# Feed-forward with whole-tile silu and product, and even tiles rounded by VectorE

## What was changed

Silu and product each become one instruction over a tile's 1024 columns, in two adjacent PSUM banks: banks 0 and 1 hold the gate half, banks 2 and 3 the other. The matmuls fill the gate's banks first, and may do so once the silu of the tile before has read them. The buffer of silu's results is 1024 columns wide, twofold, and lies in another region of SBUF. The rounding of even tiles' hidden rows moves from ScalarE to VectorE, between the product and the absmax of the new even tile. Odd tiles stay with ScalarE.

```diff
--- before.py
+++ after.py
@@ -74,7 +74,9 @@
         def sem(name):
             return stack.enter_context(nc.semaphore(name))
 
-        bank = [stack.enter_context(nc.psum_tensor(f"bank{i}", [P, 512], F32)) for i in range(8)]
+        two_banks = [stack.enter_context(nc.psum_tensor(f"two_banks{i}", [P, 1024], F32)) for i in range(2)]
+        bank = [two_banks[i // 2][:, i % 2 * 512:i % 2 * 512 + 512] for i in range(4)]
+        bank += [stack.enter_context(nc.psum_tensor(f"bank{i}", [P, 512], F32)) for i in range(4, 8)]
 
         class Region:
 
@@ -256,7 +258,8 @@
         fu = work_region.take([P, 2, 10, 2])
         fxc = work_region.take([P, 2, 2, H])
         fqT = work_region.take([P, 2, 2, KH, P], BF16)
-        fsg = work_region.take([P, 2, HALF])
+        raw_region.at = 0
+        fsg = raw_region.take([P, 2, F])
         fh = work_region.take([P, 4, F])
         fsq = work_region.take([P, 2, F], BF16)
         fhT = work_region.take([P, 2, F], BF16)
...
@@ -563,7 +567,8 @@
                 link(nc.gpsimd.tensor_tensor(u[:, 6, :], u[:, 1, :], u[:, 5, :], ALU.mult))
                 link(nc.gpsimd.tensor_scalar(u[:, 7, :], u[:, 6, :], LEAST, 1.0 / LEVELS, ALU.max, ALU.mult))
                 link(nc.gpsimd.tensor_tensor(u[:, 6, :], u[:, 7, :], minus_one[:, :], ALU.pow))
-                free(pool, f_hm, 2 * n - 2)
+                for q in range(2):
+                    free(pool, f_hm[q], n - 1)
                 nc.gpsimd.tensor_tensor(u[:, 8, :], u[:, 6, :], u[:, 5, :], ALU.mult).then_inc(f_f2, 1)
                 free(pool, f_o, 2 * n - 2)
                 nc.gpsimd.tensor_tensor(u[:, 9, :], u[:, 7, :], wmean[:, C_W + 2:C_W + 3].to_broadcast([P, 2]),
@@ -948,13 +953,19 @@
 
             def hidden(j):
                 free(dve, f_t3, j - 3)
-                for i in range(2):
-                    dve.wait_ge(f_sg, 2 * j + 1 + i)
-                    nc.vector.tensor_tensor(fh[:, j % 4, i * HALF:(i + 1) * HALF], bank[2 * i + 1][:, :], fsg[:, i, :],
-                                            ALU.mult).then_inc(f_h, 1)
+                dve.wait_ge(f_up, 2 * j + 2)
+                dve.wait_ge(f_sg, j + 1)
+                nc.vector.tensor_tensor(fh[:, j % 4, :], two_banks[1][:, :], fsg[:, j % 2, :],
+                                        ALU.mult).then_inc(f_h, 1)
+
+            def whole_hidden(j):
+                dve.wait_ge(f_f2, 2 * (j // 2) + 1)
+                dve.wait_ge(f_sq, j + 1)
+                nc.vector.tensor_scalar(fh[:, j % 4, :], fh[:, j % 4, :], fu[:, j // 2 % 2, 8, j % 2:j % 2 + 1],
+                                        MAGIC_HALF, ALU.mult, ALU.add).then_inc(f_hm[0], 1)
 
             def hidden_absmax(j):
-                dve.wait_ge(f_h, 2 * j + 2)
+                dve.wait_ge(f_h, j + 1)
                 nc.vector.tensor_reduce(fu[:, j // 2 % 2, 1, j % 2:j % 2 + 1], fh[:, j % 4, :], AX.X, ALU.max,
                                         apply_absolute_value=True).then_inc(f_amax, 1)
 
@@ -978,6 +989,9 @@
                     row_absmax(n + 1)
                 if here is not None:
                     hidden(2 * n)
+                if back is not None:
+                    whole_hidden(2 * back)
+                if here is not None:
                     hidden_absmax(2 * n)
                     hidden(2 * n + 1)
                 if last is not None:
@@ -1218,20 +1232,19 @@
             def gate(j):
                 n, q = j // 2, j % 2
                 act.wait_ge(f_a, n + 1)
-                for i in range(2):
-                    act.wait_ge(f_up, 2 * j + 1 + i)
-                    free(act, f_h, 2 * j - 1 + i)
-                    nc.scalar.activation(fsg[:, i, :], bank[2 * i][:, :], ACT.Silu,
-                                         scale=fx[:, n % 2, 7, q:q + 1]).then_inc(f_sg, 1)
+                act.wait_ge(f_up, 2 * j + 1)
+                free(act, f_h, j - 1)
+                nc.scalar.activation(fsg[:, j % 2, :], two_banks[0][:, :], ACT.Silu,
+                                     scale=fx[:, n % 2, 7, q:q + 1]).then_inc(f_sg, 1)
 
             def whole_hidden(j):
                 act.wait_ge(f_f2, 2 * (j // 2) + 1)
                 act.wait_ge(f_sq, j + 1)
                 nc.scalar.activation(fh[:, j % 4, :], fh[:, j % 4, :], ACT.Identity, bias=magic[:, 2:3],
-                                     scale=fu[:, j // 2 % 2, 8, j % 2:j % 2 + 1]).then_inc(f_hm, 1)
+                                     scale=fu[:, j // 2 % 2, 8, j % 2:j % 2 + 1]).then_inc(f_hm[1], 1)
 
             def squares(j):
-                act.wait_ge(f_h, 2 * j + 2)
+                act.wait_ge(f_h, j + 1)
                 nc.scalar.activation(fsq[:, j % 2, :], fh[:, j % 4, :], ACT.Square,
                                      accum_out=fu[:, j // 2 % 2, 0, j % 2:j % 2 + 1]).then_inc(f_sq, 1)
 
@@ -1256,8 +1269,6 @@
                     hidden_back(2 * last + 1)
                 if here is not None:
                     gate(2 * n + 1)
-                if back is not None:
-                    whole_hidden(2 * back)
                 if here is not None:
                     squares(2 * n)
                 if back is not None:
@@ -1437,17 +1448,17 @@
             def up(j):
                 n, q = j // 2, j % 2
                 pe.wait_ge(f_qT, n + 1)
-                for i in range(2):
-                    free(pe, f_h, 2 * j - 1 + i)
-                    for u in range(2):
+                for u in range(2):
+                    free(pe, (f_sg, f_h)[u], j)
+                    for i in range(2):
                         for k in range(KH):
-                            ins = nc.tensor.matmul(bank[2 * i + u][:, :], fqT[:, n % 2, q, k, :],
+                            ins = nc.tensor.matmul(bank[2 * u + i][:, :], fqT[:, n % 2, q, k, :],
                                                    up_q[u][:, k, i * HALF:(i + 1) * HALF], start=(k == 0),
                                                    stop=(k == KH - 1))
                     ins.then_inc(f_up, 1)
 
             def transpose_hidden(j):
-                pe.wait_ge(f_hm, j + 1)
+                pe.wait_ge(f_hm[j % 2], j // 2 + 1)
                 free(pe, f_hT[j % 2], j // 2)
                 to = bank[5 + j % 2][:, :].bitcast(F16)
                 for k in range(FK):
```

More of the change, by code:

```diff
@@ L310, in decoder_layer @@
                 "wo", "res", "xout"))
-        (f_mean, f_c, f_far, f_f1, f_a, f_qm, f_t1, f_qT, f_up, f_sg, f_h, f_sq, f_amax, f_f2, f_hm, f_t3,
+        (f_mean, f_c, f_far, f_f1, f_a, f_qm, f_t1, f_qT, f_up, f_sg, f_h, f_sq, f_amax, f_f2, f_t3,
          f_down, f_o) = (
             sem("f_" + n) for n in (
-                "mean", "c", "far", "f1", "a", "qm", "t1", "qT", "up", "sg", "h", "sq", "amax", "f2", "hm", "t3",
+                "mean", "c", "far", "f1", "a", "qm", "t1", "qT", "up", "sg", "h", "sq", "amax", "f2", "t3",
                 "down", "o"))
         f_hT = [sem("f_hT_even"), sem("f_hT_odd")]
+        f_hm = [sem("f_hm_even"), sem("f_hm_odd")]
         const_ffn = sem("const_ffn")
```

## The computation

```python
def rmsnorm(x):
    return x * jax.lax.rsqrt(jnp.mean(x * x, axis=-1, keepdims=True) + 1e-06)

def activation_quant(x):
    scale = 127.0 / jnp.clip(jnp.max(jnp.abs(x), axis=-1, keepdims=True), EPS, None)
    return jnp.clip(jnp.round(x * scale), -128, 127) / scale

def weight_quant(w):
    scale = 1.0 / jnp.clip(jnp.mean(jnp.abs(w)), EPS, None)
    return jnp.clip(jnp.round(w * scale), -1, 1) / scale

def bitlinear(x, w):
    xn = rmsnorm(x)
    xq = xn + jax.lax.stop_gradient(activation_quant(xn) - xn)
    wq = w + jax.lax.stop_gradient(weight_quant(w) - w)
    return jnp.einsum('bsi,oi->bso', xq, wq)

h = jax.nn.silu(bitlinear(x, w1)) * bitlinear(x, w2)   # 1024 hidden columns
return bitlinear(h, w3)                                # x is layernorm(x), 256 columns
...
x = x + ffn(layernorm(x))
```

## The kernel as it stood

| | us |
|---|---|
| median of 3 runs | 332.61 (332.1 to 338.09) |
| the profiled execution | 332.37 |
| its span | 330.1 |
| VectorE busy | 235.3 (71%) |
| ScalarE busy | 211.8 (64%) |
| TensorE matmul busy | 203.4 (62%) |
| GpSimd busy | 145.4 (44%) |

### One profiled run, no edit

One profiled execution on the slowest core, in us unless ns is written; L12 is line 12 of the kernel. 1 busy time (PEld: TensorE's weight loads), 2 busy tenths in 40 slices (PEclk: granted clock), 3 DMA queues, 4 the chain that ended last, 5 costly groups with the idle time before them and its releaser, 6 DMA issues. The chain is left out here.

```text
span 330.1 us, 4201 instructions
## 1 busy us (share of the span) xinstructions
PE 203.4 (62%) x1106; PEld 120.0 (36%) x1106; DVE 235.3 (71%) x659; ACT 211.8 (64%) x458; POOL 145.4 (44%) x263
## 2 busy tenths in 40 slices
PE   0950444355557425675994978853765877777953
PEld 0210433233434203443752654531221444443532
DVE  4569677989887645668889899654276888888442
ACT  1478769887888614486365557410254999799773
POOL 5640276001111176865574322035318677768330
PEclk9995555557776755599596767765575999799779
DMA  6999789700033132344642500000000010000011
GB/s 170 359 344 321 160 222 280 242 0 0 3 103 131 66 96 72 99 85 68 93 61 56 76 2 1 0 0 2 1 0 0 17 34 33 17 33 33 16 34 48
DMA packets 24776, 27.87 MB, mean 84 GB/s; under 512 B 3889, under 2 KB 21809, under 8 KB 24753
## 3 DMA queue, kind: packets, MB, share of 16 engines
q1 hardware_dynamic: 22640, 21.81, 22.3%
q0 software_dynamic: 2112, 5.79, 9.2%
HBM read 21.79 MB, written 5.80 MB: 84 GB/s over the span
## 5 line engine op out<-in xcount | busy, mean ns | idle before, releaser
L1444 PE MATMUL bank<-row_region,work_region 128*128 128x512 bf16 x128 | 37.5, 446 | 7.3 <-DVE work_region L953 5.1
L515 POOL DMA_INDIRECT raw_region<-expert_rows,tok_slot x32 | 31.4, 981 | 16.7 <-issue 8.2
L1354 PE MATMUL bank<-ident,work_region 128*128 128x128 f32 x56 | 15.2, 448 | 29.1 <-ACT work_region L1121 29.1
L1224 ACT ACTIVATE work_region<-bank,work_region 128x512 f32<-128x512 f32 x32 | 21.9, 687 | 14.2 <-PE bank L1444 8.9
L953 DVE TENSOR_TENSOR work_region<-bank,work_region 128x512 f32<-128x512 f32 x32 | 21.9, 690 | 11.8 <-ACT work_region L1224 10.9
L505 POOL TENSOR_TENSOR m<-m,minus_half 128x4 f32<-128x4 f32 x7 | 7.8, 1108 | 47.6 <-DVE m L905 47.5
L1444 PEld LDWEIGHTS bank<-row_region,work_region 128*128 128x128 bf16 x128 | 13.1, 110 | 27.6 <-issue 15.4
L1473 PE MATMUL bank<-row_region,work_region 128*128 128x256 bf16 x128 | 19.1, 299 | 5.8 <-DVE work_region L964 3.4
L499 POOL DMA_INDIRECT work_region<-centred_rows,slot_tok x12 | 13.0, 1080 | 21.7 <-DVE slot_tok L823 18.3
L1307 ACT ACTIVATE work_region<-bank,work_region 128x256 f32<-128x256 f32 x32 | 14.7, 472 | 11.0 <-DVE work_region L1072 11.0
L1354 PEld LDWEIGHTS bank<-ident,work_region 128*128 128x128 f32 x56 | 8.1, 204 | 34.8 <-ACT work_region L1121 34.8
(11 more groups left out here) (253 smaller groups left out, 619.8 us busy)
## 6 DMA issues: line engine op xcount, KB each, us to landing
digit_region<-in_L_ffn_w_dram SPq DMA_DIRECT2D x3, 1024.0 KB, 12.9
centred_rows<-row_region SPq DMA_DIRECT2D x1, 2080.0 KB, 15.8
x_sb<-in_x_dram SPq DMA_DIRECT2D x4, 512.0 KB, 8.0
digit_region<-in_x_by_feature_dram SPq DMA_DIRECT2D x4, 512.0 KB, 8.6
raw_region<-in_L_attn_Wg_dram SPq DMA_DIRECT2D x1, 2048.0 KB, 13.3
work_region<-in_ctx_dram SPq DMA_DIRECT2D x8, 256.0 KB, 2.7
out_dram<-work_region SPq DMA_DIRECT2D x16, 128.0 KB, 1.7
expert_rows<-raw_region SPq DMA_DIRECT2D x3, 512.0 KB, 3.2
```

The lines of the kernel that those rows point to most:

```text
L515: nc.gpsimd.indirect_dma_start(yg[:, k, j, :], None, y_dram, bass.IndirectOffsetOnAxis(ap=tok_slot[:, k, j:j + 1], axis=0)).then_inc(yg_in ...
L1224: nc.scalar.activation(fsg[:, i, :], bank[2 * i][:, :], ACT.Silu, scale=fx[:, n % 2, 7, q:q + 1]).then_inc(f_sg, 1)
L1354: ins = nc.tensor.transpose(bank[4 + t // 2][:, c:c + P], qm[:, n % 2, t, k * P:(k + 1) * P], ident[:, :])
L1444: ins = nc.tensor.matmul(bank[2 * i + u][:, :], fqT[:, n % 2, q, k, :], up_q[u][:, k, i * HALF:(i + 1) * HALF], start=(k == 0), stop=(k == ...
```

## Forecast, written ahead of the run

The prediction took a GpSimd-VectorE loop to bound the feed-forward steps; five steps of 12.2 against 49.4 us add some 11.6, the end returns 3.5: 332.6 + 11.6 - 3.5 is 340.7; predicted 340.5 us, range 335.5 to 345.

## On the chip

New time over old: 1.0235, so slower.

The changed kernel took 339.0 us (337.9 to 340.4), the kernel before 332.1 to 338.2 beside it; the ratio is 1.0235, with a 95% interval of 1.0168 to 1.0302. It is slower, as the whole interval lies above 1; whether by more than 2% is open. A difference under half a per cent is not read from times here.

The account below looks back on a forecast made before the run.

Parts of the forecast that it names:

- main cause: VectorE's rounding waits for GpSimd's scale, 5.35 us after centring begins; absmax, odd product, second absmax and statistics queue behind it.
- a loop between GpSimd and VectorE: In the feed-forward before the change, said to set the two-tile steps: five centrings span 49.4 us, 9.9 a step.
- The sum: Five steps cost 5 x 12.2 - 49.4, some 11.6 us; 332.6 + 11.6 - 3.5 is 340.7.
- The length of a step: Centring to centring after the change: 5.35 to the scale, then VectorE's queue, in all 12.05, with small gaps 12.2 us.
- The even tile's product would be done well before the scale: On VectorE in each step: with this product done early, VectorE stands still until the scale, 5.35 us after centring begins.
- 3.5 us given back after the last centring: After the last centring the loop is gone; the last two steps, no longer waiting for ScalarE, get about 3.5 us back.
- freed ScalarE: Without even-tile rounding and half the silu and product instructions, ScalarE gets about 2 us a step freer, not closing the loop.
- one candidate: Later theory: VectorE's transposed even-tile copy, down-projection, up-projection, silu and product set lower-clock steps; reordering gives 327 to 329 us.

## Looking back

### Why the prediction was right in its direction, and where its terms were off

The forecast was slower: 340.5 us, with 335.5 to 345 as range; measured were 339.0 and a ratio of 1.0235. Its main cause holds; two of its terms were off, one gain was not foreseen, and that the time came so close is in part luck.

**The cause.** VectorE's rounding of the even tile was put ahead of the absmax of the new even tile and the product of the odd one. It needs a scale that GpSimd delivers 5.4 us after it begins a centring, and GpSimd begins the next centring only after VectorE's statistics, which now queue behind that rounding. In the trace of the kernel after, VectorE stands idle up to 2.49 us ahead of the rounding, 5.2 us in five steps, and the steps grow from 9.9 to 11.6 us. That the place is the cause, not the work, is shown by runs that part the two: with the same rounding moved one product later the kernel took 332.5 us (1.0004 of the kernel before); with the rounding on ScalarE and only its wait left on VectorE it took 338.1; with the same work and no wait for the scale, 333.9 (1.0094), where neither on VectorE gave 332.7 (1.0056). And with that rounding alone, silu and product in halves as before, it took 338.7 (1.0249), in steps of 11.64 us at a granted clock of 0.79 as at 0.98.

**What set the steps before.** The forecast said that a loop between GpSimd and VectorE set the steps of the kernel before already. These two are in its chain, but so are TensorE and ScalarE. From the centring of pair 3 to that of pair 5, two steps later, it runs over GpSimd's scales and its rounding of the input rows (L546), TensorE's transposes (L1465), ScalarE's silu (L1224) and VectorE's product (L953). Line numbers are the kernel before's, and the columns are start us, us, engine, what was written and line:

```profile
258.18 1.04 POOL work_region L531
...
265.28 0.95 POOL work_region L546 x2
266.28 0.40 PE bank L1465 x4
...
268.87 0.70 ACT work_region L1224
...
269.66 0.70 DVE work_region L953
...
277.02 1.04 POOL work_region L531
```

A loop of GpSimd and VectorE alone, once in each step, came only with the rounding: in the kernel after, the chain of the step from 291.69 us holds no other engine. The sum was not hurt by this, as it took the 9.9 us before from the trace.

**The length of a step** was put at 12.2 us and is 11.6. The parts were right: 5.39 us to the rounding, and from start to start 0.67 to the absmax, 1.13 to the odd product, 1.13 to the finish, 0.39 to the second absmax and 2.88 to the next centring, in all 11.59. The forecast had added whole durations (0.75, 1.2, 1.25, 0.5), though in VectorE's rows each instruction starts about 0.08 us before the one ahead ends, and had put 0.15 us of small gaps on top. Over five steps that is 3.2 us too much: 61.0 forecast, 57.8 measured, against 49.4 before.

**The even tile's product would be done well before the scale.** This held in three steps (2.49, 1.94 and 0.62 us of idle time), hardly in the fourth (0.18), and not in the fifth, where the product itself came late. So part of the wait fell on time that VectorE spent waiting for its product anyway.

**3.5 us given back after the last centring.** This failed: from there to the end the kernel before took 32.9 us and the one after 32.8. The last pair's scales did start earlier, 19.3 us behind the last centring against 20.5. But the down-projection of the last but one even tile, kept back by VectorE's queue, now began 0.8 us behind the start of those scales (323.41 against 322.62), where it had begun 1.5 us ahead of them (316.20 against 317.72). Its 1.89 us, and the odd tile's transposes, copy and down-projection behind it, all ran into the drain, and from the start of the last scales to the end it is 13.5 us instead of 12.4. The two rows, in the kernel before and then in the kernel after (start us, us, engine line, and the idle time before it):

```profile
316.20 1.89 PE L1473 MATMUL bank<-row_region,work_region 128*128 128x256 bf16 x8 [1.09 <-DVE work_region L964]
317.72 0.20 POOL L558 TENSOR_TENSOR work_region<-work_region 128x2 f32<-128x2 f32 x1 [6.68 <-ACT work_region L1235]
```

```profile
322.62 0.19 POOL L562 TENSOR_TENSOR work_region<-work_region 128x2 f32<-128x2 f32 x1 [5.04 <-ACT work_region L1248]
323.41 1.89 PE L1484 MATMUL bank<-row_region,work_region 128*128 128x256 bf16 x8 [2.68 <-DVE work_region L975]
```

The forecast had freed ScalarE and not asked what the late rounding does to TensorE's order.

**Not foreseen: 2.2 us ahead of pair 2's centring** (247.73 before, 245.50 after). A window of 4 us of the kernel before, then of the kernel after; the columns are the stretch, its length, the busy time of PE, PEld (TensorE's weight loads), DVE, ACT and POOL, the granted clock, and DMA:

```profile
240.00:244.00 4.00, 3.62 (x11) 1.46 (x12) 2.74 (x4) 0.78 (x3) 0.19 (x1) 0.50 0.00 0
```

```profile
240.00:244.00 4.00, 2.38 (x14) 0.97 (x13) 3.93 (x4) 3.28 (x5) 0.00 (x0) 1.00 0.00 0
```

The kernel before ran these 4 us at 1.2 GHz and the one after at 2.4. From pair 1's to pair 2's centring it is 18.35 us before and 16.6 after. The kernel with halves and the rounding alone had the full clock there too, and 16.7 us; the one with wide instructions and only the wait on VectorE had 0.61, and 17.9. So the gain goes with the clock of this stretch and neither with the wide instructions nor with the place of the rounding; one trace of each kernel does not tell it from chance. It makes the two spans differ by less than the loop does: 8.3 - 2.2 - 0.1 = 6.0 us.

**Luck in the number.** The loop was forecast 3.2 us too long and the gain at the end 3.4 us too large, so their sum came out right, 8.1 us forecast and 8.2 measured, though neither term did.

**The wide silu and product** were given no gain of their own in the steps, and have none that can be measured: with them alone the ratio is 1.0056 (0.9995 to 1.0117). ScalarE has 0.8 us a step less to do (silu of a tile 1.11 us, where two halves took 1.50), and at full clock a step is 0.2 us shorter. After the result I expected more of them, 326 to 329 us once the rounding was out of the way; that missed, since three of the five steps, in which TensorE's granted clock averages 0.81 to 0.88, stay at 10.6 to 11.1 us. Which path holds those steps is not settled: when TensorE's down-projection of the even tile was put behind the next pair's first up-projection, to take it out of one candidate, steps stayed long (up to 12.36 us) and the kernel took 337.7 us.

### What to carry to other kernels

When work is moved from one engine to another, ask first what it waits for and what stands behind it in the new queue, and only then how long it takes: a rounding of 0.75 us a step left the time unchanged in one place and cost 6.5 us one product earlier. If two engines feed each other once per step, write down the loop with its starts; an instruction that needs the loop's late result belongs behind everything that does not. And a saving on an engine with idle time is worth what the chain behind it lets through, here nothing that a run can show.

### What the runs showed of the hardware

The rounding on VectorE holds GpSimd up. GpSimd's L545, an operation on 128x2 elements, took 0.73 to 0.74 us in five of the six steps from 245 us on, each time started within 0.1 us of VectorE's rounding, and 0.20 us in the one where it started 0.06 us ahead of it; in the kernel before the same operation took 0.19 to 0.20 in each. The row is in the timeline of the step in the section on the result, at 297.15. In the step where L545 came first, the operation behind it (L546 of the kernel after, on 128x2 elements too) took 0.60 us, where it takes 0.22. The Trainium skill, SBUF — State Buffer, section "SBUF: two separate sides", says that VectorE, in a mode that uses two ports, and GpSimd take the same pair of ports as a lock for a whole instruction, and that the one that comes second blocks; the 0.74 against 0.19 us agrees with that. It can have cost little here, since GpSimd waits 2.4 us at the end of the step shown anyway.

The other thing is how a step's length goes with TensorE's clock, in a kernel where no engine is busy all the time. In the kernel before, a step took 9.3 us at a granted clock of 1.00 and 10.7 at 0.90. But the mean over a step does not set its length. With wide silu and product, the rounding on ScalarE and a spare rounding on VectorE, two steps in a row took (columns as in the 4 us windows above):

```profile
276.89:288.32 11.43, 8.76 (x58) 5.11 (x58) 8.28 (x13) 9.62 (x13) 7.90 (x21) 0.90 0.08 25
288.32:297.95 9.63, 6.71 (x47) 3.84 (x46) 8.37 (x13) 7.07 (x8) 7.89 (x21) 0.91 0.08 27
```

In the first the granted clock was 0.50 in the first 2.1 us, and VectorE's even product began 4.0 us behind the centring; in the second it was 1.00 there and fell only at the end, and the product began 2.2 us behind the centring. These 1.8 us are the whole difference: it counts where in the step TensorE is slow.

Once the loop between VectorE and GpSimd was as long as this path or longer, in the kernel after, a step took 11.58 us at 0.79 and 11.59 at 0.96. An added wait can thus cost less than its length in a step that the clock had stretched already: the step from pair 4's to pair 5's centring grew by 2.3 us (9.29 to 11.58), the one from pair 6's to pair 7's by 0.9 (10.74 to 11.59).
